# Attention, passage of batches: the first pair's maxima between quarters of the value tiles, two value tiles ahead of the projection, banks by a table

**Profile.** One profiled execution on the slowest core, in us unless ns is written; L12 is line 12 of the kernel. 1 busy time (PEld: TensorE's weight loads), 2 busy tenths in 40 slices (PEclk: granted clock), 3 DMA queues, 4 the chain that ended last, 5 costly groups with the idle time before them and its releaser, 6 DMA issues. The chain is left out here.

```text
span 2154.8 us, 34842 instructions
## 1 busy us (share of the span) xinstructions
PE 1876.2 (87%) x9947; PEld 1191.8 (55%) x9948; DVE 1248.7 (58%) x3033; ACT 846.6 (39%) x1408; POOL 677.2 (31%) x762
## 2 busy tenths in 40 slices
PE   4799988999989899898999985799999959999990
PEld 0555543655544655444645532577777747888870
DVE  3456657356667356566356653755555556675567
ACT  1325555245554145463255560322222204555441
POOL 0101115101116001125011124655445569650066
PEclk8789999989999899999899997899999979999995
DMA  5312231321231222222222305222222267754498
GB/s 206 89 28 47 60 104 40 90 53 45 51 89 63 66 60 60 60 59 69 59 59 60 79 1 196 84 93 92 88 88 93 93 226 249 249 169 148 139 333 325
DMA packets 107081, 229.60 MB, mean 107 GB/s; under 512 B 23704, under 2 KB 23704, under 8 KB 106924
## 3 DMA queue, kind: packets, MB, share of 16 engines
q1 hardware_dynamic: 81968, 166.89, 25.9%
q0 software_dynamic: 14848, 50.34, 6.8%
q10 hardware_dynamic: 10112, 10.51, 1.6%
HBM read 111.23 MB, written 66.12 MB: 82 GB/s over the span
## 5 line engine op out<-in xcount | busy, mean ns | idle before, releaser
L401 ACT ACTIVATE pr<-sc 128x1024 f32<-128x1024 f32 (+3 forms) x384 | 307.9, 811 | 265.0 <-PE sc L670 245.0
L325 POOL TENSOR_SCALAR_AFFINE_SELECT pr<-pr 128x256 f32<-128x256 f32 x256 | 105.7, 413 | 952.1 <-ACT pr L401 951.9
L690 PE MATMUL O<-pr,V 128*32 128x512 f32 (+3 forms) x3072 | 328.3, 501 | 14.5 <-ACT oD L413 14.4
L514 DVE TENSOR_REDUCE mx<-ring 128x1 f32<-128x512 f32 x256 | 169.5, 678 | 240.4 <-PE ring L645 238.9
L510 DVE CUSTOM_DVE_ANT_0 ring<-ring,mask 128x512 f32<-128x512 f32 (+3 forms) x512 | 240.8, 511 | 67.0 <-PE ring L645 64.7
L670 PE MATMUL sc<-stk 128*128 128x512 f32 (+3 forms) x768 | 245.0, 401 | 15.0 <-ACT pr L401 12.9
L670 PEld LDWEIGHTS sc<-stk 128*128 128x128 f32 x768 | 116.9, 191 | 255.2 <-ACT pr L401 155.0
L645 PE MATMUL ring<-stk 96*128 96x512 f32 (+3 forms) x768 | 216.3, 381 | 10.2 <-DVE mx L510 4.7
L645 PEld LDWEIGHTS ring<-stk 96*128 96x128 f32 x768 | 144.2, 202 | 57.3 <-DVE mx L510 18.9
L636 PE MATMUL ring<-hhi,whi 128*128 128x512 f32 x256 | 112.0, 437 | 27.8 <-DVE hlo L489 15.8
L539 DVE RECIPROCAL oD<-oD 128x128 f32<-128x128 f32 x128 | 117.6, 934 | 28.4 <-ACT oD L413 28.4
(11 more groups left out here) (277 smaller groups left out, 3806.4 us busy)
## 6 DMA issues: line engine op xcount, KB each, us to landing
stk<-st SPq DMA_DIRECT2D x384, 128.0 KB, 2.4
x_e<-xs SPq DMA_DIRECT2D x79, 256.0 KB, 2.6
ys<-y_e SPq DMA_DIRECT2D x79, 256.0 KB, 2.1
xt<-in_L_attn_x_dram ACTq DMA_DIRECT2D x16, 512.0 KB, 6.2
st<-in_L_attn_x_dram SPq DMA_DIRECT2D x32, 256.0 KB, 2.7
x1d<-pr SPq DMA_DIRECT2D x32, 256.0 KB, 2.0
raw_e<-in_L_ffn_w_up_dram POOLq DMA_DIRECT2D x16, 512.0 KB, 5.1
raw_e<-in_L_ffn_w_down_dram POOLq DMA_DIRECT2D x16, 512.0 KB, 5.9
```

The source lines that it names most:

```text
L325: nc.gpsimd.affine_select(out=t, in_=t, compare_op=ALU.is_ge, fill=0.0, base=0, pattern=[[0, 2], [1, P]], channel_multiplier=-1).then_inc( ...
L401: nc.scalar.activation(pr[:, g % PRB, :, off:], sc[g % 2][:, :, off:], ACT.Exp, scale=SCALE).then_inc(exp_done, 1)
L514: nc.vector.tensor_reduce(mx[:, heads[0]:heads[-1] + 1, qt, part], bank[:, 0:len(heads) * w].rearrange("p (e k) -> p e k", e=len(heads)), ...
L690: last = nc.tensor.matmul(O[row:row + 32, off:], V[:, col:col + DH], pr[:, g % PRB, e, off:], start=(i == 0), stop=(i == 4 * c + 3))
```

**Timings so far.**

- median of 3 runs: 2158.68 us (2154.5 to 2159.29)
- span of the profiled execution: 2154.8 us
- TensorE busy: 1876.2 us (87%)
- VectorE busy: 1248.7 us (58%)
- ScalarE busy: 846.6 us (39%)
- GpSimd busy: 677.2 us (31%)

**Task.**

```python
h = _layernorm(x, axis=-1) * (1 + ca) + sa
kqv = (h @ Wqkv + bqkv).reshape(b, s, 3, NUM_HEADS, HEAD_SIZE)
q, k, v = kqv[:, :, 0], kqv[:, :, 1], kqv[:, :, 2]
scores = jnp.einsum('bsnh,btnh->bnst', k, q) / math.sqrt(HEAD_SIZE)
scores = jnp.triu(scores) + -10000.0 * jnp.tril(ones, k=-1)
attn = jax.nn.softmax(scores, axis=2)
out = jnp.einsum('bnkq,bknh->bqnh', attn, v)
x = x + ga * (out.reshape(b, s, 512) @ Wo + bo)
h = _layernorm(x, axis=-1) * (1 + cb) + sb
x = x + gb * _ffn(h)
```

**Patch.** The order of TensorE's work ahead of pair 0 becomes: value tiles 0 and 1, the four projection blocks, value tiles 2 to 7. The twenty blocks of maxima of pair 0 are put between the quarters (three matmuls each) of the value tiles, from the third quarter of tile 3 to the third of tile 6, one or two a quarter. The transposes of the maxima come before the third quarter of tile 7. A value tile waits for the split of its own rows; the projections still wait for all eight. ScalarE evicts the transposed maxima before value tile 7. The three shared banks are no longer given out in turn: a table, built as the program is made, takes the bank that was given out longest ago, leaving out the one in which a value tile is being accumulated.

```diff
+AHEAD_V = 2
...
-    ring = ["p"] * 4 + ["v"] * NT + ["m"] * NM + ["mt"] * 2
+    NQ = 4
+    M_FROM, M_TO = 3 * NQ + 2, 6 * NQ + 3
+    MT_QUARTER = 7 * NQ + 2
+
+    def first_maxima(quarter):
+
+        done = lambda q: NM * min(max(q - M_FROM, 0), M_TO - M_FROM) // (M_TO - M_FROM)
+        return range(done(quarter), done(quarter + 1))
+
+    ring, bank_at = [], []
+
+    def take(kind, kept=()):
+
+        free = [z for z in range(3) if z not in kept]
+        last = lambda z: max((n for n, at in enumerate(bank_at) if at == z), default=z - 3)
+        ring.append(kind)
+        bank_at.append(min(free, key=last))
+        return bank_at[-1]
+
+    def take_values(j, maxima):
+        z = take("v")
+        if maxima:
+            for quarter in range(NQ * j, NQ * j + NQ):
+                if quarter == MT_QUARTER:
+                    for _ in range(2):
+                        take("mt", (z,))
+                for _ in first_maxima(quarter):
+                    take("m", (z,))
+
+    for j in range(AHEAD_V):
+        take_values(j, False)
+    for _ in range(4):
+        take("p")
+    for j in range(AHEAD_V, NT):
+        take_values(j, True)
...
+        def bank_of(kind, n):
+            return rb[bank_at[positions[kind][n]]]
+
+        def before_in_bank(at):
+
+            older = [n for n in range(at) if bank_at[n] == bank_at[at]]
+            return older[-1] if older else None
...
             def batch(b, more):
+                for j in range(AHEAD_V):
+                    v_evac(b, j)
                 p_evac(b, 0, range(4))
-                for j in range(NT):
+                for j in range(AHEAD_V, NT - 1):
                     v_evac(b, j)
                 mt_evac(b, 0)
+                v_evac(b, NT - 1)
...
             def bank_for(b, kind, n, more=True):
 
-                at = ring_at(kind, n)
-                if at < 3:
+                at = positions[kind][n]
+                old = before_in_bank(at)
+                if old is None:
                     pe.wait_ge(u_ready, b * NT + PRIMED)
                     pe.wait_ge(h_ready, b * NT + NT)
                 else:
-                    old = at - 3
                     while ring[old] == "hT" and not more:
-                        old -= 3
+                        old = before_in_bank(old)
...
-            def values(b, j):
+            def values(b, j, between):
+                pe.wait_ge(hlo_ready, b * NT + j + 1)
                 bank = bank_for(b, "v", j)
...
                 for n, (x_, w_, k) in enumerate(terms):
+                    if between and n % (len(terms) // NQ) == 0:
+                        between(NQ * j + n // (len(terms) // NQ))
                     last = nc.tensor.matmul(bank[:, :], x_(k), w_[:, k, 2 * D:3 * D],
                                             start=(n == 0), stop=(n == len(terms) - 1))
...
             def batch(b, more):
+                def between(quarter):
+                    if quarter == MT_QUARTER:
+                        m_transpose(b, 0)
+                    for n in first_maxima(quarter):
+                        if n == 0:
+                            pe.wait_ge(stk_in[0], stk_count(b, 0, 1))
+                        m_scores(b, 0, n)
+
+                for j in range(AHEAD_V):
+                    values(b, j, None)
                 project(b, 0, range(4))
-                for j in range(NT):
-                    values(b, j)
-                pe.wait_ge(stk_in[0], stk_count(b, 0, 1))
-                for n in range(NM):
-                    m_scores(b, 0, n)
-                m_transpose(b, 0)
+                for j in range(AHEAD_V, NT):
+                    values(b, j, between)
```

More of the change, by code:

```diff
@@ L190, in attention_phase @@
     P_AT = (0, 2, 4, 6)
-    ring = ["p"] * 4 + ["v"] * NT + ["m"] * NM + ["mt"] * 2
+    NQ = 4
[26 more added lines that the diff above has]
+        take_values(j, True)
     for p in range(NPAIR - 1):
         for s in range(NST):
-            ring += ["m"] * (M_DUE[s] - (M_DUE[s - 1] if s else 0))
+            for _ in range(M_DUE[s] - (M_DUE[s - 1] if s else 0)):
+                take("m")
             if p % 2 == 0 and p + 2 < NPAIR and s in P_AT:
-                ring.append("p")
+                take("p")
             if s == MT_AT:
-                ring += ["mt"] * 2
-    ring += ["w", "hT"] * NT
+                for _ in range(2):
+                    take("mt")
+    for _ in range(NT):
+        take("w")
+        take("hT")
     TOTAL = {k: ring.count(k) for k in set(ring)}
-    assert len(ring) % 3 == 0, len(ring)
+    LAST = {z: max(n for n, at in enumerate(bank_at) if at == z) for z in range(3)}
+    assert all(ring[n] in ("w", "hT") for n in LAST.values())
     ctx = ExitStack()
@@ L257, in attention_phase @@
             positions.setdefault(kind, []).append(at)
-        def ring_at(kind, n):
-            return positions[kind][n]
+        def bank_of(kind, n):
[3 more added lines that the diff above has]
+            return older[-1] if older else None
         def stk_count(b, s, pairs):
@@ L372, in p_evac @@
                             act.wait_ge(stk_in[s], stk_count(b, s, 2 * hg))
-                    u_ = ring_at("p", 4 * hg + n)
                     act.wait_ge(p_done, b * 16 + 4 * hg + n + 1)
-                    nc.scalar.activation(st[:, 2 * which, c * CH:(c + 1) * CH], rb[u_ % 3][:, :], ACT.Identity,
+                    nc.scalar.activation(st[:, 2 * which, c * CH:(c + 1) * CH], bank_of("p", 4 * hg + n)[:, :], ACT.Identity,
                                          bias=K.bias[:, which * KC + hg:which * KC + hg + 1]).then_inc(p_hi, 1)
@@ L379, in v_evac @@
                 act.wait_ge(v_done, b * NT + j + 1)
-                nc.scalar.activation(V[:, j * D:(j + 1) * D], rb[ring_at("v", j) % 3][:, :], ACT.Copy).then_inc(v_ready, 1)
+                nc.scalar.activation(V[:, j * D:(j + 1) * D], bank_of("v", j)[:, :], ACT.Copy).then_inc(v_ready, 1)
             def mt_evac(b, p):
@@ L387, in mt_evac @@
                     act.wait_ge(mt_done, b * 16 + 2 * p + z + 1 + PRIMED)
-                    bank = rb[ring_at("mt", 2 * p + z) % 3]
+                    bank = bank_of("mt", 2 * p + z)
                     for e in range(2):
@@ L457, in batch @@
                     for j in range(NT):
-                        h_evac(b + 1, rb[ring_at("hT", j) % 3], j)
+                        h_evac(b + 1, bank_of("hT", j), j)
             load_rows(0)
             for j in range(NT):
-                h_evac(0, rb[ring_at("hT", j) % 3], j)
+                h_evac(0, bank_of("hT", j), j)
             with act.Fori(0, NB - 1) as b:
@@ L494, in p_low @@
                     which, c = n // 2, n % 2
-                    bank = rb[ring_at("p", 4 * hg + n) % 3]
+                    bank = bank_of("p", 4 * hg + n)
                     dve.wait_ge(p_hi, b * 16 + 4 * hg + n + 1)
@@ L503, in m_reduce @@
                 heads, qt, k0, w, part = MUSES[n]
-                bank = rb[ring_at("m", NM * p + n) % 3]
+                bank = bank_of("m", NM * p + n)
                 dve.wait_ge(m_done, b * NPAIR * NM + p * NM + n + 1)
@@ L573, in batch @@
                 for j in range(NT):
-                    bank = rb[ring_at("w", j) % 3]
+                    bank = bank_of("w", j)
                     dve.wait_ge(w_done, b * NT + j + 1 + PRIMED)
@@ L608, in bank_for @@
                         pe.wait_ge(freed[before], done)
-                return rb[at % 3]
+                return rb[bank_at[at]]
             def transposes(f, bank, j):
@@ L736, in _ @@
                     pe.wait_ge(h_ready, j - 2)
-                transposes(0, rb[ring_at("hT", j) % 3], j)
+                transposes(0, bank_of("hT", j), j)
             with pe.Fori(0, NB - 1) as b:
```

**After the run.** The kernel now needs 0.6% less time.

| kernel | time, us | before on the same chip | ratio (95% interval) |
|---|---|---|---|
| changed | 2145.12 (2144.22 to 2147.71) | 2158.06 | 0.994 (0.9925 to 0.9955) |

The change makes the kernel 12.9 us faster, 0.6%; 29 us were forecast.

What follows compares the result with a forecast made beforehand. TensorE, then VectorE with 12.8 us of maxima, bounds the passage; laying these beside value tiles starts the exponential 5 to 8 us sooner, plus about 1 us, over four batches about 29 us: 2130 us, 8 in 10 between 2113 and 2147.

Steps and rivals of the forecast that it cites:

- TensorE would start about 2.1 us sooner: Batch start: value tiles wait only for the ring, freed by ScalarE at 388.16, not the last split; about 2.1 us sooner.
- the stacked rows would land later: Pair 0's stacked rows: projections end 1 to 3.5 us later, so rows land at about 413 to 415, before about 411.5.
- TensorE would stand about 3 us: At pair 0's first maximum, reached 4.2 us after the projection, TensorE waits about 3 us for the stacked rows.
- Two other terms: Rows landing at about 413 to 415; then 18 us value work and maxima, 1.5 eviction, 3.5 bank waits to the exponential.
- tiles 4 to 7 would each wait 0.9 us: Value tiles 4 to 7 each get the bank of the tile just before: about 0.9 us each, 3.5 us.
- what the sum made of the stand: One batch's sum: the stand before the first maximum counts about 3 us; the exponential still starts 5 to 8 us sooner.
- the sentence on the slower outcome: Row and bank waits drop the clock; four value tiles at 5.1 for 2.8 us; about 2168 us; slower 0.04.
- an extra 1 us of gain: Pair after the first exponential meets the full clock more often, worth about 1 us more a batch.
- the middle of the forecast: First exponential of a batch starts at 436 to 438.5, 5 to 8 us sooner than before.
- multiply one passage by four: The sum made for one batch is taken for four batches: about 29 us.

**Why the forecast was right in direction and twice too large.**

The measured outcome, 12.9 us faster where 29 were forecast (2145.1 for 2130 us), has one main cause: with two value tiles ahead of the projection, TensorE reaches the first maximum of a batch's pair 0 3.0 us before the stacked rows have landed, stands there in each of the four passages (11.9 us), and gets the low clock for what follows (9.9 us in the passages; with only the stand filled with useless matmuls the kernel took 2135.1 us, 10.7 us less). With one tile ahead in place of two, and nothing else changed, it took 2124.0 us, 20.5 us less than the changed one, close to the 21.8 us of stand and clock together.

- That TensorE would start about 2.1 us sooner was right: in the second passage it starts 0.05 us after the last eviction of the transposed rows in place of 2.36 us. The idle time before it fell from 3.91 to 1.59 us, and the clock, 0.51 before, is 1.00. This front part alone, with the maxima left in one block, measured 2148.5 us, 8.9 us less than before the change. The changed kernel gains only 4 us more than that. The interleaving with no tile ahead measured 2134.2 us, 23.2 us less than before the change; about 5 us of that came at the start of the passages, where the clock was low for a shorter time, and not from the interleaving.
- That the stacked rows would land later and TensorE would stand about 3 us was right: 2.99 us.
- Two other terms were off and largely cancelled, which is luck. The forecast had the rows land 24.8 to 26.8 us after the last eviction of the transposed rows; the first maximum started after 24.3. From there to the first exponential it had 23 us (18 for value tiles and maxima, 1.5 for one more eviction, 3.5 for the bank waits). With the stand filled, so that the clock stayed high, it took 25.4 us (411.46 to 436.82). The bank waits in it were 3.4 us, as forecast, so the rest of the way was put 2.5 us too low.
- That tiles 4 to 7 would each wait 0.9 us for the bank of the tile before was right: 0.87, 0.87, 0.87 and 0.78 us. With another bank for them, and no maxima in a tile's first quarter, the kernel took 2132.9 us and 11.6 us came back, in two of the passages with a shorter stretch at the low clock as well.
- The step that failed is what the sum made of the stand. It counted the stand as time only, and put a fall of the clock behind it in the sentence on the slower outcome, beside an extra 1 us of gain for a clock that would be "more often" full. The forecast had in its own row that 3.91 us of idle time were followed by 0.51 of the clock, and gave a stand of 3 us no share of that in its sum. In the changed kernel the low clock followed all four stands (0.54 after 2.99 us in the second passage). The forecast put the first exponential 47.8 to 50.3 us after the last eviction. It came after 51.1, 53.3 and 50.5 us in the three later passages, and after 49.6, 49.6 and 49.2 us once the stand was filled, inside what was forecast. Against the middle of the forecast, 6.5 us gained a passage, these three lack 7.0 us in sum, and the clock is 6.4 of it. The Trainium skill's page "TensorE: Matmul & The Clock Gate" (section "HAM oscillation — how this bites in real kernels") describes this: a wait for a transfer between bursts of matmuls throws the array back to the low clock. The trace agrees in that, with 0.54 after the wait of 2.99 us.
- The second failure was to multiply one passage by four. In the first passage of the program TensorE runs at the low clock at the start with either order (its first twelve matmuls take 4.6 us before and 5.3 us after the change, against 2.8 us at the full clock), and before the change it started 1.4 us after the eviction, not 2.4. With the two tiles ahead alone, without the interleaving, this passage became 1.0 us shorter where the others became 4.7 to 4.8. The projection ended 5.3 us later in place of 0.9. The two lines are the last eviction of the projection in the first passage, before and changed, behind last evictions of the transposed rows at 76.72 and 77.56 us:

```profile
91.30 0.69 ACT L375 ACTIVATE st<-ring,bias 128x512 fp32r<-128x512 f32 x1 [2.10 <-PE ring L636]
```

```profile
97.39 0.69 ACT L419 ACTIVATE st<-ring,bias 128x512 fp32r<-128x512 f32 x1 [2.11 <-PE ring L686]
```

  The passage is 1.8 us longer than before. Filling the stand makes it 1.7 us shorter than before; 6.5 were forecast.
- The account: for the passages 4 x 6.5 = 26 us were forecast, measured were 10.6. Of the 15.4 us missing 9.9 are the clock, 4.8 the first passage (6.5 less 1.7), and 0.7 the rest. The forecast's other term, about 1 us a batch in the pairs that follow, was about right: the stretches behind the first exponentials are 3.8 us shorter in sum, though the same stretches scatter by over 2 us between the kernels.

What stays open: why the low clock lasted about 10.2 us in the first and third passage and 3.4 us in the second and fourth, around stands almost equally long (with other banks for the value tiles it was 6.9, 3.4, 3.4 and 6.8 us), and why it did not come at all after 3.55 us of idle time in one passage of the kernel with no tile ahead. And from the last exponential to the end the profiled run of before took 867.5 us and those of the seven other kernels 869.8 to 872.4 us. There is one profile of before only, so whether that is scatter or an effect of the change is not known.

**What to carry to other kernels.**

Work moved ahead of a producer delays whatever waits for the producer's result; measure the length of that result's way (eviction, copies, landing) and put just enough other work between the two. Here one tile more or less is 20 us. Give a stand of TensorE near 3 us a price for the half-speed stretch that may follow, 1.4 to 3.6 us here, besides its own length. It is not certain to come: it followed all eight stands for the rows, and was missing once after 3.55 us of idle time. Filling a stand with useless matmuls tells the two costs apart, and both can be saved by ordering. And when the banks are given out by who was served longest ago, a long group counts from its start, so its successor gets the bank that is freed last.

**What the runs showed of the hardware.**

- After 2.92 to 3.01 us of idle time at the full clock the next matmuls ran at 1.2 GHz in all four passages of the changed kernel; after 1.59 to 1.69 us they ran at 2.4 GHz. Forty-eight matmuls that do nothing useful made the program 10.7 us faster.
- The length of the idle time did not decide it alone. With no tile ahead TensorE was idle for 3.85, 3.60 and 3.55 us before the second, third and fourth passage: the clock fell 0.9 and 1.2 us after the matmuls had begun again in the first two and stayed at 1.00 in the last.
- The stretch at the low clock after the same stand was about 3.4 us long in two passages and 10.2 us in two; it cost 1.4 to 1.5 us and 3.5 to 3.6 us.
- In the changed kernel the first maximum started 7.15 us after the start of the last projection's eviction (407.37 to 414.52 us); between them lie VectorE's part and the copies into the stacked operand, about 0.6 us apart and 2.4 us from issue to landing.
